# Ones and value copies handed to ScalarE, and a fifth buffer for projected units, in a six-stage decoder on one core

## The chip, the core and the metric

The kernel runs on one core of a Trainium2 chip. The metric is device time in microseconds (us), the median of several runs. Five engines work side by side, each through its own queue in order: TensorE (PE, with its weight loads as PEld), VectorE (DVE), ScalarE (ACT), GpSimd (POOL) and SyncE (SP), which here only starts transfers. They wait for one another through semaphores that are written out by hand. SBUF is the on-chip memory, PSUM the eight banks that TensorE writes into.

## What is computed

Two decoder layers over x of 2 x 1024 tokens and 256 features, 16 heads of 16 features, with a context of 77 tokens; all in float32:

```python
x = x + L0_attn(_layernorm(x))           # self attention, ternary weights, result rounded to 4 bits
x = x + L0_xattn(_layernorm(x), ctx)     # cross attention
x = x + L0_ffn(_layernorm(x))            # 8 experts, each token goes to one
x = x + L1_attn(_layernorm(x))           # self attention with rotary embedding, no biases
x = x + L1_xattn(_layernorm(x), ctx)     # cross attention
x = x + L1_ffn(_layernorm(x))            # three trees of 16 leaves give q, k, v of one attention

# L1_attn:
q, k, v = (proj(Wq), proj(Wk), proj(Wv))
q, k = _apply_rope(q, k, cos, sin)       # q * cos + rotated q * sin, the same for k
scores = einsum('bhqd,bhkd->bhqk', q, k) / sqrt(16)
out = einsum('bhqk,bhkd->bhqd', softmax(scores), v) @ Wo.T
```

## The kernel before

The six stages run one after the other (index 0 to 5; self attention is 0 and 3, cross attention 1 and 4, the experts 2, the trees 5). Each opens with a layer normalisation. VectorE gathers statistics per 128-token tile, ScalarE takes a square root (L895), VectorE makes the reciprocal and one correcting step (L1070 to L1077) and then writes 16 normalised tiles (L1079); TensorE turns them (L494) and ScalarE copies them out of PSUM (L907). The projections (L586) begin when all are turned.

An attention stage projects queries and keys in units of 128 features x 512 tokens (16 units in a self stage, 10 in a cross stage). TensorE projects a unit, ScalarE takes it out of PSUM. In the second self stage the unit is rotated first: ScalarE copies it (L935), GpSimd multiplies it by the cosine (L1548), TensorE applies the rotation (L713), VectorE multiplies by the sine and adds (L1182, L1184). Each unit is then split into a high and a low part of float32: ScalarE rounds the high part into a buffer `parts[u % PARTS]` (L925; L944 in the other attention stages), and the low part is the difference (GpSimd at L1537 in the second self stage, VectorE elsewhere). SP stores the buffer to memory (L1694) and later loads the units back per group of four heads into `q_stack` (L1727) and `k_stack` (L1731), in the layout that the scores need. With `PARTS = 4`, the rounding of unit u waits for the store of unit u - 4. SP's queue is in order too: store 0, 1, 2, 3, then the loads of group 0, which wait for the landing of those stores, then store 4 and a part of the next group's loads, and so on.

The softmax needs each row's maximum beforehand. TensorE computes score chunks for it (L574, three per step, two into banks 5 and 6 and one into bank 7), VectorE reduces them (L1139), and the row maxima, turned on TensorE (L557), go as extra rows into `q_stack` (L1164, L1165, and GpSimd's small transfers at L1579). In `k_stack` rows of ones stand against them, so that the score matmul (L649) subtracts the maximum by itself. GpSimd fills these ones ahead of each self stage: first the value tile `va` as a whole (L1520, its column of ones gives the softmax sums), then six blocks of `k_stack`, 32 partitions x 2048 (L1525). It starts with this in the second self stage when the experts' outputs have been added to x, because `va` and `k_stack` lie in the same arena of SBUF as the expert buffers; `k_stack` lies under the expert weights, `va` reaches further, under other expert buffers. VectorE, GpSimd and SP wait for all of them (`pool_marks`) before the projected units.

After the units come 16 value tiles: TensorE projects (L605, PSUM banks 0 and 1 in turn), VectorE copies the tile into `va` (L1227; with a bias it adds, L1225), and three score chunks and their maxima follow on TensorE and VectorE behind each tile. Only when all 16 copies are done do the 128 steps of the main loop begin: scores (L649), exponentials on ScalarE (L969), products with the values (L627), and further chunks for the maxima of later groups, at places that a fixed table of weights sets (`lead`).

In the experts' stage TensorE computes two matmul blocks per expert (L749 and L760) with ScalarE's Relu between them (L993); the results go to memory and GpSimd gathers them back per token (L1598); VectorE adds them to x (L1369).

Of the kernel before, what the change touches and what calls it, by code (L numbers as in the profile page):

```python
# [19 lines left out]
ALU = mybir.AluOpType  # L20
# [3 lines left out]
P = 128  # L24
B, S, D = 2, 1024, 256
# [30 lines left out]

PARTS = 4
CHUNKS = 32
# [108 lines left out]
def pool_marks(a):  # L167

    return {0: 7, 1: 8, 3: 15, 4: 16}[a.index]

# [40 lines left out]
def decoder_kernel(nc, d, out):  # L211
    ctx = ExitStack()
    with ctx:
# [207 lines left out]
        s_xback = sem("s_xback")  # L421
        s_pool0 = sem("s_pool0")
        ev = sem("dve_order")
        nv = [0]
# [467 lines left out]
        def _(act):  # L892
# [17 lines left out]
            def attention(a, s, o):  # L910
# [37 lines left out]
                if a.rope:  # L948
                    high_part(len(units(a)) - 1)

                if a.rope:
# [31 lines left out]
            def experts():  # L983
# [3 lines left out]
                for e in range(E_):  # L987
                    for ht in range(F_ // P):
                        u = e * (F_ // P) + ht
                        act.wait_ge(m["h"], u + 1)  # L990
                        if e >= 2 and ht == 0:
                            act.wait_ge(m["y"], 2 * (e - 1))
                        act.activation(hid[e % 2][:, ht, :], ps[:, 1 + u % 3, 0:C_], ACT.Relu,  # L993
                                       bias=ff_bias[:, u:u + 1]).then_inc(m["hev"], 1)

            def leaves():
# [64 lines left out]
        def _(dve):  # L1061
# [52 lines left out]
            def attention(a, s, o):  # L1114
# [105 lines left out]
                for t in range(B if a.cross else NT):  # L1220
                    dve.wait_ge(s["vpj"], o["vpj"] + t + 1)
                    dst = va[0:a.krows, t, 0:H * VW].rearrange("p (h n) -> p h n", n=VW)[:, :, 0:DH]
                    src = ps[0:a.krows, t % 2, 0:D].rearrange("p (h n) -> p h n", n=DH)
                    if a.bias:
                        ins = dve.tensor_tensor(dst, src, wts["bv"][0:a.krows, :].rearrange("p (h n) -> p h n", n=DH), ALU.add)  # L1225
                    else:
                        ins = dve.tensor_copy(dst, src)  # L1227
                    ins.then_inc(s["vev"], 1)
                    max_items(done[0] + a.fill)
# [282 lines left out]
        def _(pool):  # L1512
            for n in range(SUBLAYERS):
                if n in AT:
# [4 lines left out]
                    if n in (0, 3):  # L1519
                        pool.memset(va[:, :, :], 1.0).then_inc(s_pool0, 1)  # L1520
                        for i in range(6):

                            pool.wait_ge(s_pool0, 8 * (n // 3) + i + 1)
                            p = 32 + HALF * (i % 2)
                            pool.memset(k_stack[i // 2][p:p + 32, :, :].bitcast(F32), 1.0).then_inc(s_pool0, 1)  # L1525
# [98 lines left out]
        def _(sp):  # L1624
# [44 lines left out]
            for n in range(SUBLAYERS):  # L1669
                if n in AT:  # L1670
# [26 lines left out]
                    def load(gi, first=0, last=6):  # L1697
# [9 lines left out]
                        if first == 0:  # L1707
                            sp.wait_ge(s_pool0, pool_marks(a))
                        if a.cross and gi == 0:
                            for blk in range(6):  # L1710
# [204 lines left out]
```

## Time and profile before

| | us |
|---|---|
| median of 3 runs | 1887.86 |
| lowest, highest | 1885.28, 1896.14 |
| the profiled execution, whole | 1896.17 |
| its span, first to last instruction | 1894.0 |

| engine | busy us | share of the span |
|---|---|---|
| TensorE matmuls | 1516.7 | 80% |
| VectorE | 1180.9 | 62% |
| ScalarE | 875.2 | 46% |
| GpSimd | 302.3 | 16% |

The shares are averages over stages with different limits; the second self stage lies between about 900 and 1390 us. A row of the timeline gives the start, the busy time, the engine, the line of the kernel, what is written from what, how many instructions were merged, and in brackets the idle time of that engine just before, with what ended it. The chain is the work that ended last, followed back from the end: start, length, engine and line. The granted clock is the share of TensorE's full 2.4 GHz that the chip allowed; the lower level, 1.2 GHz, reads 0.5.

### The profile page before, as it was taken

Reading aid. Unit: us, or ns where it says so; the run is one execution under the profiler, and the core shown is the slowest. Engines: PE = TensorE matmul, PEld = TensorE weight load, DVE = VectorE, ACT = ScalarE, POOL = GpSimd, SP = SyncE. Lnnn points to the kernel's source line nnn. Section 1 sums busy time; section 2 is a strip of 40 time slices with the busy share of each in tenths; the row PEclk is TensorE's granted clock in tenths of the full one; section 3 lists DMA queues with packets and bytes.
Section 4 is the critical chain, followed back from the end, with each engine's and each line's share of the span. In section 5 each row is a group of like instructions: output and inputs, shape, how many; then the busy total and the mean of one; then the engine's idle time right before and its main releaser. Section 6 shows DMA issues by size and latency. Waiting matters only on the chain.

```text
span 1894.0 us, 23511 instructions
## 1 busy us (share of the span) xinstructions
PE 1516.7 (80%) x8319; PEld 825.8 (44%) x8319; DVE 1180.9 (62%) x2186; ACT 875.2 (46%) x1301; POOL 302.3 (16%) x362
## 2 busy tenths in 40 slices
PE   1799999998736882993779999999876873879898
PEld 1243333333523372882334333333352362767566
DVE  7378888996685461113777899988375483545333
ACT  1315777777422621221312777777732620557222
POOL 3000111100001103004740000001001103633300
PEclk7768999999966975997877999999996985989999
DMA  4740366600017232531380222220049227887200
GB/s 156 173 105 1 79 138 135 132 2 2 1 45 161 37 112 80 167 117 56 87 212 1 35 35 35 35 35 2 1 116 202 37 50 227 259 236 219 64 22 22
DMA packets 126979, 171.89 MB, mean 91 GB/s; under 512 B 22903, under 2 KB 92523, under 8 KB 126736
## 3 DMA queue, kind: packets, MB, share of 16 engines
q1 hardware_dynamic: 111440, 138.60, 30.9%
q0 software_dynamic: 15424, 31.80, 5.3%
q8 instruction: 67, 1.10, 0.3%
q14 instruction: 48, 0.39, 0.1%
HBM read 100.73 MB, written 69.29 MB: 90 GB/s over the span
## 4 chain that ended last, share of the span: by engine, by line
PE 55%; DVE 23%; issue 7%; DMA 7%; ACT 4%; POOL 2%; SPq 2%; POOLq 0%; DVEq 0%; ACTq 0%
PE ps L627 13%; DVE arena L1139 12%; PE ps L574 11%; PE ps L649 4%; PE ps L749 3%; PE ps L760 3%; PE ps L863 3%; PE ps L586 3%; PE ps L840 3%; PE ps L795 2%; ACT arena L969 2%; PE ps L605 2%; PE ps L803 2%; DMA arena<-leaf_in 2%; PE ps L494 1%
## 5 line engine op out<-in xcount | busy, mean ns | idle before, releaser
L1139 DVE TENSOR_REDUCE arena<-ps 128x2 f32<-128x1024 f32 (+2 forms) x800 | 675.2, 886 | 134.3 <-PE ps L574 79.7
L969 ACT ACTIVATE arena<-ps 128x1024 f32<-128x1024 f32 (+1 forms) x576 | 558.8, 1023 | 257.6 <-PE ps L649 255.7
L574 PE MATMUL ps<-k_stack,q_stack 48*128 48x512 f32 x1024 | 316.7, 496 | 64.6 <-DVE arena L1139 39.2
L627 PE MATMUL ps<-arena 128*32 128x512 f32 x2304 | 316.8, 622 | 4.0 <-ACT norm L961 2.5
L574 PEld LDWEIGHTS ps<-k_stack,q_stack 48*128 48x128 f32 x1024 | 129.0, 193 | 364.1 <-DVE arena L1139 309.6
L649 PE MATMUL ps<-q_stack,k_stack 50*128 50x512 f32 x1024 | 254.7, 436 | 5.9 <-ACT arena L969 3.5
L1579 POOL DMA_DIRECT2D q_stack<-arena x128 | 66.0, 522 | 741.1 <-DVEq L1168 717.7
L649 PEld LDWEIGHTS ps<-q_stack,k_stack 50*128 50x128 f32 x1024 | 128.8, 190 | 51.1 <-ACT arena L969 33.6
L494 PE MATMUL ps<-ident,norm 128*128 128x128 f32 x192 | 43.8, 393 | 109.0 <-DVE norm L1079 108.2
L627 PEld LDWEIGHTS ps<-arena 128*32 128x32 f32 x2304 | 46.2, 109 | 93.6 <-issue 69.2
L494 PEld LDWEIGHTS ps<-ident,norm 128*128 128x128 f32 x192 | 34.4, 214 | 116.3 <-issue 108.1
L993 ACT ACTIVATE arena<-ps,arena 128x256 f32<-128x256 f32 x64 | 30.3, 473 | 117.5 <-PE ps L749 117.5
L1453 DVE COPY arena<-ps 128x256 f32<-128x256 f32 x93 | 39.6, 426 | 65.2 <-PE ps L803 50.6
L586 PE MATMUL ps<-norm,arena 128*128 128x512 f32 x128 | 66.1, 654 | 14.3 <-DVE arena L1109 13.5
L785 PE MATMUL ps<-ident,arena 128*128 128x128 f32 x186 | 37.0, 283 | 41.1 <-DMA arena<-leaf_in 41.1
L795 PE MATMUL ps<-arena 128*128 128x128 f32 x372 | 61.7, 289 | 8.8 <-issue 6.4
L569 PE MATMUL ps<-arena 96*128 96x77 bf16 x512 | 39.2, 223 | 36.7 <-DMA arena<-q_parts 23.1
L1606 POOL DMA_INDIRECT leaf_in<-norm,arena x48 | 47.5, 989 | 102.8 <-DMA norm<-xn_d 88.5
L979 ACT ACTIVATE arena<-ps 128x256 f32<-128x256 f32 x64 | 24.5, 383 | 84.2 <-PE ps L683 84.2
L863 PE MATMUL ps<-arena 128*128 128x256 f32 x256 | 58.2, 379 | 2.8 <-DMA arena<-leaf_out,arena 2.0
L749 PE MATMUL ps<-arena 128*128 128x256 f32 x256 | 59.7, 394 | 0.8 <-DVE arena L1352 0.8
L840 PE MATMUL ps<-arena 128*128 128x512 f32 x128 | 58.9, 603 | 0.6 <-DVE arena L1453 0.6
(223 smaller groups left out, 2015.8 us busy)
## 6 DMA issues: line engine op xcount, KB each, us to landing
arena<-in_moe_w SPq DMA_DIRECT2D x16, 1024.0 KB, 7.9
q_stack<-q_parts SPq DMA_DIRECT2D x192, 64.0 KB, 5.6
k_stack<-k_parts SPq DMA_DIRECT2D x96, 128.0 KB, 6.2
leaf_in<-arena POOLq DMA_DIRECT2D x3, 4096.0 KB, 17.2
arena<-q_parts SPq DMA_DIRECT2D x96, 128.0 KB, 4.8
arena<-leaf_in SPq DMA_DIRECT2D x45, 256.0 KB, 3.7
leaf_out<-arena SPq DMA_DIRECT2D x45, 256.0 KB, 2.8
q_parts<-arena SPq DMA_DIRECT2D x16, 512.0 KB, 9.3
```

Source lines behind the costliest of these rows:

```text
L494: mm = pe.transpose(ps[:, u % 2, (k * 2 + t) * P:(k * 2 + t + 1) * P], xn[:, 2 * u + t, k * P:(k + 1) * P], ident[:, :])
L574: mm = pe.matmul(ps[:, bank + c - first, :], queries(a, gi, j, False, qc * CH + qt * P, P), keys(a, gi, j, False, kc * CH, CH), start=True ...
L586: mm = pe.matmul(ps[:, u % 2, 0:w], wts[which][:, k, hh * P:(hh + 1) * P], src[:, k, c:c + w], start=(k == 0), stop=(k == KD - 1))
L627: mm = pe.matmul(ps[32 * j:32 * j + 32, 4, :], va[:, t, h * VW:h * VW + 32], probs[n % 2][:, j, :], start=(kt == 0), stop=(kt == a.ktiles ...
L649: mm = pe.matmul(ps[0:a.krows, 2 * pr + j % 2, :], keys(a, gi, j, True, kt * P, a.krows), queries(a, gi, j, True, qc * CH, CH), start=True ...
L749: mm = pe.matmul(ps[:, 1 + u % 3, 0:C_], w1e[e % 3][:, k, ht * P:(ht + 1) * P], disp_t[e % 2][:, k, :], start=(k == 0), stop=(k == KD - 1))
L795: mm = pe.matmul(ps[:, 2 + b % 2, 0:P], wb1[b % 3][:, k, :], xb_t[b % 2][:, k, :], start=(k == 0), stop=(k == KD - 1))
L840: mm = pe.matmul(ps[:, 2 * (t % 2) + kc, :], fq_t[:, k, t * P:(t + 1) * P], fk_t[:, k, (t // 8) * S + kc * CH:(t // 8) * S + (kc + 1) * CH ...
L863: mm = pe.matmul(ps[:, 6 + t % 2, 0:D], f_pt[t % 2][:, kt, :], fv[:, (t // 8) * 8 + kt, :], start=(kt == 0), stop=(kt == S // P - 1))
L969: act.activation(probs[n % 2][0:a.krows, 2 * pr:2 * pr + 2, :], ps[0:a.krows, 2 * pr:2 * pr + 2, :], ACT.Exp, scale=scale)\
L1139: dve.tensor_reduce(dst, src, AX.X, ALU.max).then_inc(s["mfree"], 1)
L1579: pool.dma_start(q_stack[slot][p:p + 1, qc, :, :].bitcast(F32) .rearrange("p j (q n) -> p (j q) n", n=P), row_parts[8 * par:8 * par + 8, h ...
```

## The change

Three things change, and line numbers after the change are 1 to 14 higher.

First, the six blocks of ones in `k_stack` for the second self stage are no longer filled by GpSimd but copied by ScalarE, at the end of the experts' stage, when the last expert matmul is done (`m["y"]` at 16). A new semaphore `s_ones` counts them, and SP waits for it before it loads a group in the second self stage. GpSimd still fills `va` there, and in the first self stage both.

Second, in the stage without biases (the second self stage) ScalarE copies the 16 value tiles out of PSUM, after its last unit, and VectorE only reduces maxima there.

Third, `PARTS` is 5: the units of all attention stages go through five buffers, in the arena 4 KB a partition each.

```diff
-PARTS = 4
+PARTS = 5
 def pool_marks(a):
-    return {0: 7, 1: 8, 3: 15, 4: 16}[a.index]
+    return {0: 7, 1: 8, 3: 9, 4: 10}[a.index]
...
 # ScalarE, attention, after the last unit
+                if not a.bias:
+                    act.wait_ge(s_pool0, pool_marks(a))
+                    for t in range(NT):
+                        act.wait_ge(s["vpj"], o["vpj"] + t + 1)
+                        act.activation(va[:, t, 0:H * VW].rearrange("p (h n) -> p h n", n=VW)[:, :, 0:DH],
+                                       ps[:, t % 2, 0:D].rearrange("p (h n) -> p h n", n=DH), ACT.Copy)\
+                           .then_inc(s["vev"], 1)
...
 # ScalarE, experts, at the end
+                act.wait_ge(m["y"], 2 * E_)
+                for i in range(6):
+                    p = 32 + HALF * (i % 2)
+                    act.activation(k_stack[i // 2][p:p + 32, :, :].rearrange("p j (c n) -> p (j c) n", n=P),
+                                   ones[p:p + 32, :].unsqueeze(1).broadcast_to([32, 2 * S // P, P]), ACT.Copy)\
+                       .then_inc(s_ones, 1)
...
 # VectorE, attention
                 for t in range(B if a.cross else NT):
-                    dve.wait_ge(s["vpj"], o["vpj"] + t + 1)
...
-                        ins = dve.tensor_copy(dst, src)
-                    ins.then_inc(s["vev"], 1)
...
 # GpSimd, ahead of the self stages (n is the stage)
-                        for i in range(6):
+                        for i in range(6 if n == 0 else 0):
...
 # SP, load of a group
                             sp.wait_ge(s_pool0, pool_marks(a))
+                            if a.rope:
+                                sp.wait_ge(s_ones, 6)
```

On GpSimd, between the gather of the expert results (L1598) and the first product with the cosine (L1548), there stood before:

```order
L1598 DMA arena<-eo_d,arena 128x256 x16
L1520 MEMSET arena 128x4592
L1525 MEMSET k_stack_52 32x2048 x2
L1525 MEMSET k_stack_53 32x2048 x2
L1525 MEMSET k_stack_54 32x2048 x2
L1548 ISA
L1548 TENSOR_TENSOR arena<-arena 128x512 x2
```

and now:

```order
L1610 DMA arena<-eo_d,arena 128x256 x16
L1532 MEMSET arena 128x4592
L1560 ISA
L1560 TENSOR_TENSOR arena<-arena 128x512 x2
L1549 TENSOR_TENSOR arena<-arena 128x512
```

The six fills are gone from there. On ScalarE, from the last Relu of the experts to the first copies of units, there stood before:

```order
L993 ACTIVATE arena<-ps,arena 128x256 x64
L895 ACT_TABLE_LOAD
L895 ACTIVATE sd<-ve 128x16
L907 ACTIVATE norm<-ps 128x2x256 x8
L935 ACTIVATE arena<-ps 128x512 x2
```

and now, with the six copies ahead of the table load for the square root:

```order
L1001 ACTIVATE arena<-ps,arena 128x256 x64
L1006 ACTIVATE k_stack_52<-ones 32x2048 x2
L1006 ACTIVATE k_stack_53<-ones 32x2048 x2
L1006 ACTIVATE k_stack_54<-ones 32x2048 x2
L896 ACT_TABLE_LOAD
L896 ACTIVATE sd<-ve 128x16
L908 ACTIVATE norm<-ps 128x2x256 x8
```

The ones now stand ahead of the normalisation on an engine that waits for the experts' last matmul. On VectorE, at the first value tiles of the second self stage, there stood before (L1139 are maxima, L1227 a value copy):

```order
L1139 TENSOR_REDUCE arena<-ps 128x2
L1139 TENSOR_REDUCE arena<-ps 128x1
L1227 COPY arena<-ps 128x16x16
L1139 TENSOR_REDUCE arena<-ps 128x2
L1139 TENSOR_REDUCE arena<-ps 128x1
L1227 COPY arena<-ps 128x16x16
```

and now, to the end of the first group's maxima (L1153 are the maxima):

```order
L1153 TENSOR_REDUCE arena<-ps 128x2
L1153 TENSOR_REDUCE arena<-ps 128x1
L1153 TENSOR_REDUCE arena<-ps 128x2
L1158 TENSOR_TENSOR arena<-arena 128x4x2x2
L1153 TENSOR_REDUCE arena<-ps 128x1
```

The maxima keep their order and the 16 copies between them have moved to ScalarE, behind its last unit (`L955 ACTIVATE arena<-ps 128x16x16`).

## Rows read from the trace of the kernel before

**Rows 1.** chain, experts to second self stage: start, length, engine, line, how many

```profile
902.55 9.20 DVE norm L1079 x5
...
918.64 3.67 PE ps L586 x8
```

**Rows 2.** timeline, VectorE and GpSimd at the same place

```profile
896.49 3.93 POOL L1520 MEMSET arena<- 128x4592 f32 x1 [3.86 <-DVE x L1369]
...
898.98 1.47 DVE L1070 TENSOR_SCALAR ve<-mv 128x16 f32<-128x16 f32 x1
...
900.47 11.22 POOL L1525 MEMSET k_stack<- 32x2048 f32 x6
...
901.43 0.87 DVE L1076 TENSOR_SCALAR tmp_r<-tmp_r 128x16 f32<-128x16 f32 x1
...
902.55 12.84 DVE L1079 TENSOR_SCALAR norm<-x,mv,rstd 128x256 f32<-128x256 f32 x16
```

**Rows 3.** timeline, the same code ahead of the second cross stage

```profile
1396.65 0.17 DVE L1076 TENSOR_SCALAR tmp_r<-tmp_r 128x16 f32<-128x16 f32 x1
...
1397.07 5.26 DVE L1079 TENSOR_SCALAR norm<-x,mv,rstd 128x256 f32<-128x256 f32 x16
...
1405.36 1.29 PE L586 MATMUL ps<-own_w 128*128 128x154 f32 x8 [0.78 <-ACT norm L907]
```

**Rows 4.** timeline, TensorE in the second self stage, units and value tiles

```profile
966.61 0.73 PE L574 MATMUL ps<-k_stack,q_stack 48*128 48x512 f32 x3
...
988.22 2.07 PE L605 MATMUL ps<-arena,norm 128*128 128x256 f32 x4
...
991.38 2.07 PE L605 MATMUL ps<-arena,norm 128*128 128x256 f32 x4
...
1003.11 1.13 PE L605 MATMUL ps<-arena,norm 128*128 128x256 f32 x4
...
1004.17 1.06 PE L574 MATMUL ps<-k_stack,q_stack 48*128 48x512 f32 x3
...
1005.17 1.13 PE L605 MATMUL ps<-arena,norm 128*128 128x256 f32 x4
...
1017.46 0.29 PE L557 MATMUL ps<-ident,arena 128*32 128x128 f32 x1 [0.41 <-DVE arena L1139]
...
1019.99 1.15 PE L649 MATMUL ps<-q_stack,k_stack 50*128 50x512 f32 x4 [2.24 <-DVE arena L1227]
```

**Rows 5.** chain, one value tile at full clock

```profile
1002.96 1.73 DVE arena L1139 x2
...
1004.69 0.33 DVE arena L1227
```

**Rows 6.** timeline, last expert matmuls and the sine load

```profile
860.98 7.17 PE L760 MATMUL ps<-arena 128*128 128x256 f32 x32 [0.56 <-ACT arena L993]
...
904.69 0.43 SPq L1680 DMA_DIRECT2D arena<-in_c_sin  x1
```

**Rows 7.** timeline, what waits for transfers in the second self stage

```profile
954.23 1.19 PE L574 MATMUL ps<-k_stack,q_stack 48*128 48x512 f32 x3 [7.00 <-DMA k_stack<-k_parts]
...
956.02 0.63 ACT L925 ACTIVATE arena<-arena 128x512 fp32r<-128x512 f32 x1 [9.97 <-DMA q_parts<-arena]
```

**Rows 8.** issues of transfers: KB each, median us to landing

```profile
arena<-in_c_sin SPq DMA_DIRECT2D x1, 512.0 KB, 4.4
```

**Rows 9.** stretches: length, PE and PEld busy, PEclk (first two: L627 alone)

```profile
1120.00:1330.00 210.00, 84.61 (x640) 12.56 (x640) 1.00 0.23 28
...
1018.50:1044.00 25.50, 9.61 (x40) 1.00 (x40) 0.53 0.01 1
...
108.00:152.00 44.00, 43.94 (x103) 23.46 (x103) 32.49 (x48) 0.00 (x0) 2.76 (x5) 0.51 0.11 31
```

**Rows 10.** timeline, first L627 at the lower clock, first at full clock

```profile
1025.23 1.93 PE L627 MATMUL ps<-arena 128*32 128x512 f32 x8
...
1045.13 1.07 PE L627 MATMUL ps<-arena 128*32 128x512 f32 x8
```

More of the change, by code:

```diff
@@ L422, in decoder_kernel @@
         s_pool0 = sem("s_pool0")
+        s_ones = sem("s_ones")
         ev = sem("dve_order")
@@ L1220, in attention @@
                 for t in range(B if a.cross else NT):
-                    dve.wait_ge(s["vpj"], o["vpj"] + t + 1)
-                    dst = va[0:a.krows, t, 0:H * VW].rearrange("p (h n) -> p h n", n=VW)[:, :, 0:DH]
-                    src = ps[0:a.krows, t % 2, 0:D].rearrange("p (h n) -> p h n", n=DH)
                     if a.bias:
-                        ins = dve.tensor_tensor(dst, src, wts["bv"][0:a.krows, :].rearrange("p (h n) -> p h n", n=DH), ALU.add)
-                    else:
-                        ins = dve.tensor_copy(dst, src)
-                    ins.then_inc(s["vev"], 1)
+                        dve.wait_ge(s["vpj"], o["vpj"] + t + 1)
+                        dst = va[0:a.krows, t, 0:H * VW].rearrange("p (h n) -> p h n", n=VW)[:, :, 0:DH]
+                        src = ps[0:a.krows, t % 2, 0:D].rearrange("p (h n) -> p h n", n=DH)
+                        dve.tensor_tensor(dst, src, wts["bv"][0:a.krows, :].rearrange("p (h n) -> p h n", n=DH), ALU.add)\
+                           .then_inc(s["vev"], 1)
                     max_items(done[0] + a.fill)
@@ L1520, in _ @@
                         pool.memset(va[:, :, :], 1.0).then_inc(s_pool0, 1)
-                        for i in range(6):
-                            pool.wait_ge(s_pool0, 8 * (n // 3) + i + 1)
+                        for i in range(6 if n == 0 else 0):
+                            pool.wait_ge(s_pool0, i + 1)
                             p = 32 + HALF * (i % 2)
```

## The prediction

> **What bounds the kernel now.** One core, so the question is which wait ends last in each stage that the change touches. I read the chain of work that ended last for the stretch from the end of the experts into the second self stage, then the timeline of the same stretch, then the stretch in which the values are projected.
>
> The chain shows the gap between experts and second self stage as one thread: square root, normalisation, transposes, projections. In it the normalisation on VectorE (L1079) takes 9.20 us for its first five tiles [rows 1]. The timeline says why: from 900.47 to 911.69 GpSimd fills the six blocks of ones (11.22 us, L1525), and VectorE's 16 normalisations, which run in the same time, take 12.84 us; the small L1076 takes 0.87 us [rows 2]. The same code one stage later, with no GpSimd work beside it, takes 5.26 us and 0.17 us [rows 3]. So the fill is not waited for by any semaphore that matters (nobody needs the ones before the first scores); it slows the engine that the chain runs through.
>
> The value stage (L605 on TensorE, L1227 on VectorE) has two faces. At TensorE's lower clock a tile takes 991.38 - 988.22 = 3.16 us, TensorE without a gap; at full clock 1005.17 - 1003.11 = 2.06 us, of which TensorE needs 1.06 for the projection and the three score chunks behind it 1.00, though three chunks take only 0.73 where nothing holds them (the row at 966.61) [rows 4]. The chain runs through VectorE there: 1.73 us of maxima and 0.33 us of copy per tile, 2.06 together [rows 5]. After the last tile TensorE sits idle 2.24 us until the last copy [rows 4].
>
> **The change part by part.** *Six fills leave GpSimd.* From the first normalisation to the first projection it is 918.64 - 902.55 = 16.09 us now [rows 1, 2], and 1405.36 - 1397.07 = 8.29 us undisturbed [rows 3]: 7.80 us. L1076 gives 0.87 - 0.17 = 0.70 us. Sum 8.5 us, all on the chain. The bigger fill of the value tile (L1520, 3.93 us, to 900.42) stays, and with it the 1.47 us of L1070 [rows 2]; I count nothing there. If TensorE's transposes were at the lower clock throughout I would lose under 1 us of this; bounds 7.5 to 8.5.
>
> *The fills arrive on ScalarE.* They wait for the last expert matmul, 860.98 + 7.17 = 868.15 [rows 6]. ScalarE's copy of 512 elements a partition takes 0.63 us [rows 7]; four times the elements take at most four times that, 2.5 us, and six make 15.1: done by 883.3. ScalarE's next duty is the square root behind L1070, at 898.98 + 1.47 = 900.45 [rows 2]; 17 us of slack cover the copies and the table load now queued behind them. Cost 0. What else queues behind them on ScalarE is only that root; SP's new wait on the ones comes at the first load of the keys, long after. What is next to be late when the stage moves forward is the cosine and sine tables: SP issues the second at 904.69 after the first normalised tile [rows 6], which itself comes about 2 us earlier, and it lands in 4.4 us [rows 8], so at about 907; the first projection would stand at 910.1. Not late.
>
> *The value copies move to ScalarE.* VectorE loses 16 copies. At the lower clock TensorE is the bound and nothing changes. At full clock the tile loses VectorE's 0.33 us [rows 5] and is then held by 1.73 us of maxima on VectorE, or 1.06 + 0.73 = 1.79 us of TensorE [rows 4]; I take 1.80. Ten of the sixteen tiles ran so, the first five at the lower clock and the last to be counted apart: 10 x 0.26 = 2.6 us; bounds 0 and 3.3. The last copy stands behind VectorE's maxima and row work; on ScalarE it follows its projection at once, so the first scores start at 1017.75 and not 1019.99: 2.2 us [rows 4]. ScalarE's queue is empty until then, and its exponentials behind the copies need those same scores. Together 4.8 us, bounds 1 and 5.6.
>
> *Five buffers.* ScalarE's rounding of a unit waits for the store of the unit four before: in the second self stage from 946.05 until 956.02, 9.97 us [rows 7]. That looks like a prize, but TensorE itself waits until 954.23 for the first group's keys [rows 7], which SP loads only after the first four stores have landed, whatever the number of buffers. Behind that wait TensorE computes unit 11 before it needs anything from unit 10. The first self stage and the second cross stage have the same pair of waits, in the same order. So the cover is TensorE's wait on the load; were it gone, the stage would get nearly all of the 10 us. I take 0, with bounds of 1.8 us either way (956.02 - 954.23 for a gain; as much for a loss, because GpSimd's subtractions shift against VectorE's adds).
>
> Sum: 8.5 + 2.6 + 2.2 + 0 = 13.3 us. The profiled execution took 1896.17 us, so it would become 1882.9. That execution lies at the top of the runs shown (median 1887.86, highest 1896.14); since the result will be a median too, I take the 13.3 off the median: 1874.6 us, 0.7% faster.
>
> **The rivals.** All but the last two agree on the 8.5 us.
>
> *The clock does not fall at the start of the main loop.* From 1018.5 to 1044 the granted clock is 0.53, that is almost all at the lower level of 1.2 GHz, right behind the idle 2.24 us [rows 9]. Five steps of eight L627 matmuls pass in it, from 1025.23 to 1045.13 [rows 10], 3.98 us each; later 640 such matmuls, 80 steps, take 210 us [rows 9], 2.63 each. If the clock stays up because that gap is gone, 5 x 1.35 = 6.8 us more are gained: 1867.8 us. For it: the fall follows the gap. Against: a 1.17 us wait for the first exponential stays. The Trainium skill (TensorE: Matmul & The Clock Gate, section HAM oscillation) says that gaps in which TensorE has nothing to do bring its clock down and that the work behind them starts cold; by that rule this rival would be the forecast. The trace agrees only in part: between 108 and 152 the clock was down while TensorE was busy throughout [rows 9]. I give it 20%.
>
> *The whole value stage at the lower clock* (this one ends slower). In the first self stage the same tiles ran cold from 108 to 152, with TensorE busy 43.94 of 44 us [rows 9]. If the moved start puts the second stage there, eleven tiles that took 2.06 take 3.16: +12.1 us, and the 2.6 are lost: 12.1 - 8.5 - 2.2 = +1.4, 1889.3 us. It turns slower once ten of the eleven are cold. For it: nothing in the kernel sets the clock, and the first stage shows the state. Against: in the second stage the clock came back after five tiles. 12%.
>
> *The copies give nothing*, because the bank of the score chunks holds the tile at 2.06 and the first scores then wait for VectorE's maxima instead of its copy: 8.5 alone, 1879.4 us. For it: one pair of banks for wide chunks. Against: the 0.33 us stand on the chain itself. 13%.
>
> *The ones come late*, so that the change does not do what it says: should a copy of 32 x 2048 take more than (900.45 - 868.15) / 6 = 5.4 us, the square root waits; at 7.6 us all 13.3 are gone. No row of ScalarE suggests it. 2%.
>
> **How the numbers follow.** Forecast 45%, clock stays up 20%, copies give nothing 13%, cold value stage 12%, late ones 2%, and 8% for what I don't see, evenly around. The forecast's own range is 1871 to 1879 by the bounds of its terms. Runs of the same kernel differ by up to 11 us (1885.28 to 1896.14), so the range that should hold eight times in ten reaches from below the second case to above the third: 1863 to 1886; left out are the cold stage, the late ones and a little on either side. A measurement of this kernel can tell about 0.5%, 9.4 us, so faster means under 1878.4: nine tenths of the forecast (41%), the second case (20%), a third of the third (4%), half of the rest (4%): 69%. Slower means over 1897.3: 5%, from the late ones and the worst of the cold stage. The remaining 26% are the same.
>
> **What would show it.** The 16 normalisations of the second self stage at about 5.3 us in a row and the first projection about 8.3 us after the first of them; L1076 at 0.17; six ScalarE copies of about 2 us between 868 and 882 and the square root no later after its releaser than now; cosine work on GpSimd waiting for ScalarE, not for a load. In the value stage at full clock a tile near 1.8 us, and an idle of TensorE before the first scores of well under 1 us. For the buffers: ScalarE's long wait on a store gone or one unit later, and TensorE's wait for the keys as long as before. I am wrong if the normalisations still stretch, if the wait for the keys grows by what the stage gained, or if the stretches at the lower clock change by more than 10 us in either direction, which would drown the rest.

## The result and the profile after

The changed kernel took 1876.26 us (median of 20 runs, 1869.27 to 1890.06), the kernel before 1892.05 beside it (20 runs, 1879.43 to 1906.48): a ratio of 0.9928, 95% interval 0.9902 to 0.9954. A second comparison (experiment `after_again`) gave 0.9965, 0.9937 to 0.9993. Both say faster, by 0.1% to 1%; the 13.3 us of the forecast are 0.7%. The profiled execution has a span of 1870.4 us, the one before 1894.0: 23.6 us apart, more than the runs are. The first question is therefore what of these 23.6 us belongs to the change.

The place that the chain ran through comes first. This is the timeline of the changed kernel around the second self stage's normalisation, several engines in order of time (start, busy time, engine and line, what is written from what, count, idle time before it and what ended that). L1084, L1090 and L1093 are the lines that were L1070, L1076 and L1079.

```profile
857.01 11.57 ACT L1006 ACTIVATE k_stack<-ones 32x2048 fp32r<-32x2048 f32 x6 [7.26 <-PE ps L761]
885.35 3.93 POOL L1532 MEMSET arena<- 128x4592 f32 x1 [3.76 <-DVE x L1381]
887.84 1.47 DVE L1084 TENSOR_SCALAR ve<-mv 128x16 f32<-128x16 f32 x1
889.34 0.22 ACT L896 ACTIVATE sd<-ve 128x16 f32<-128x16 f32 x1 [19.46 <-DVE ve L1084]
890.29 0.17 DVE L1090 TENSOR_SCALAR tmp_r<-tmp_r 128x16 f32<-128x16 f32 x1
890.71 5.25 DVE L1093 TENSOR_SCALAR norm<-x,mv,rstd 128x256 f32<-128x256 f32 x16
898.69 3.67 PE L587 MATMUL ps<-norm,arena 128*128 128x512 f32 x8 [0.78 <-ACT norm L908]
901.52 1.27 POOL L1560 TENSOR_TENSOR arena<-arena 128x512 f32<-128x512 f32 x1 [12.24 <-ACT arena L936]
934.33 1.19 PE L575 MATMUL ps<-k_stack,q_stack 48*128 48x512 f32 x3 [7.05 <-DMA k_stack<-k_parts]
936.14 0.63 ACT L926 ACTIVATE arena<-arena 128x512 fp32r<-128x512 f32 x1 [7.12 <-DMA q_parts<-arena]
```

The six copies take 11.57 / 6 = 1.93 us each, and ScalarE still waits 19.46 us for VectorE before the square root. The normalisations take 5.25 us in place of 12.84 and the small L1090 0.17 in place of 0.87 [rows 2]; both now read as ahead of the second cross stage [rows 3]. From the first normalisation to the first projection it is 898.69 - 890.71 = 7.98 us, before 16.09. The fill that stayed (3.93 us) still holds L1084 for 1.47 us. GpSimd's cosine work waits for ScalarE (L936), not for a load. TensorE's wait for the first keys is 7.05 us, before 7.00 [rows 7]. ScalarE's long wait for a store is 7.12 us now and 9.97 before, and ends 936.14 - 934.33 = 1.81 us behind TensorE's wait, before 1.79 [rows 7].

Then the value tiles: the timeline of the changed kernel at full clock and at the end (chunks L575, values L606, maxima L1153, copies L955).

```profile
983.89 1.13 PE L606 MATMUL ps<-arena,norm 128*128 128x256 f32 x4
985.05 0.39 ACT L955 ACTIVATE arena<-ps 128x256 f32<-128x256 f32 x1 [1.66 <-PE ps L606]
985.50 3.68 DVE L1153 TENSOR_REDUCE arena<-ps 128x2 f32<-128x1024 f32 x4 [0.22 <-PE ps L575]
987.80 1.13 PE L606 MATMUL ps<-arena,norm 128*128 128x256 f32 x4
995.62 1.13 PE L606 MATMUL ps<-arena,norm 128*128 128x256 f32 x4
997.39 0.28 PE L558 MATMUL ps<-ident,arena 128*32 128x128 f32 x1 [0.21 <-DVE arena L1153]
997.63 0.72 PE L650 MATMUL ps<-q_stack,k_stack 50*128 50x512 f32 x4
```

A copy now follows its projection at once (983.89 + 1.13 = 985.02, and 985.05). Two tiles take 987.80 - 983.89 = 3.91 us, 1.96 each, where 2.06 stood [rows 4]; VectorE's maxima fill 3.68 of them. The 2.24 us ahead of the first scores are gone: from the start of the last value tile to the first scores it is 997.63 - 995.62 = 2.01 us. In the trace before it was 1019.99 - 1015.48 = 4.51 us [rows 4, and this row of the timeline]:

```profile
1015.48 1.13 PE L605 MATMUL ps<-arena,norm 128*128 128x256 f32 x4
```

Five tiles still ran at the lower clock first.

To say where the 23.6 us are, I took the same five distances in every trace, each as the difference of the starts of two rows (the first from the end of the experts' last matmul). A is from there to the first projection, B from the first chunk of scores to the first value tile, C from there to the first scores of the main loop, D from these to the next layer norm; the last column is the time at which the first self stage, which the ones and the copies do not touch, starts its main loop.

| kernel | buffers | A | B | C | D | first self stage |
|---|---|---|---|---|---|---|
| before | 4 | 50.49 | 24.33 | 41.43 | 375.50 | 151.97 |
| changed | 5 | 41.72 | 25.95 | 37.35 | 370.32 | 139.34 |
| after_again (the changed kernel) | 5 | 41.98 | 25.96 | 37.33 | 370.22 | 151.85 |
| ones_only | 4 | 41.84 | 25.79 | 40.95 | 368.38 | 139.09 |
| copies_only | 4 | 50.18 | 25.10 | 37.91 | 374.27 | 151.97 |
| buffers_only | 5 | 50.57 | 25.77 | 40.95 | 370.36 | 138.79 |
| after_four | 4 | 42.12 | 25.34 | 37.98 | 374.29 | 151.75 |
| half_fills | 4 | 45.73 | 26.60 | 40.94 | 371.42 | 139.08 |
| late_ones | 4 | 50.81 | 26.81 | 41.37 | 370.52 | 138.56 |
| best | 4 | 40.89 | 26.29 | 38.04 | 374.00 | 151.57 |
| best_five | 5 | 40.46 | 25.94 | 37.91 | 374.15 | 138.15 |
| two_pairs | 5 | 41.96 | 25.90 | 38.01 | 370.37 | 138.44 |
| early_table | 5 | 41.99 | 26.21 | 38.01 | 366.25 | 139.26 |
| best_all | 5 | 40.61 | 26.03 | 38.07 | 366.32 | 151.66 |

Of the 23.6 us, A gives 8.8 and C 4.1, B takes 1.6, and D gives 5.2. Another 12.9 come from the first self stage, which starts its layer norm at 11.9 us in both and the next one 533.75 us later before and 520.84 after; the stages not named are 5.7 us longer after, together. The last column shows what these 13 us are: the first scores of that stage stand at about 139 or at about 152 us, whichever kernel ran, and the changed kernel shows both. One stretch of three traces tells them apart (its bounds and length, PE, PEld, DVE, ACT and POOL busy, PEclk, DMA share, GB/s). The kernel before:

```profile
105.00:140.00 35.00, 34.11 (x81) 17.96 (x80) 26.36 (x38) 0.30 (x1) 2.29 (x4) 0.55 0.23 61
```

The changed kernel:

```profile
105.00:140.00 35.00, 31.67 (x116) 16.41 (x114) 34.50 (x54) 1.04 (x2) 3.23 (x6) 1.00 0.24 67
```

The changed kernel again, in after_again:

```profile
105.00:140.00 35.00, 34.15 (x80) 18.07 (x80) 26.24 (x39) 0.06 (x1) 2.29 (x4) 0.55 0.27 65
```

The granted clock is 0.55 or 1.00 there. So 13 us of the difference of the two profiles are a matter of the clock's history in a stage that the ones and the copies leave alone. The changed kernel shows both histories; of the kernel before there is one trace, but ones_only, half_fills and late_ones, which leave its first self stage as it is, stand at 139 us. These 13 us are no part of the change.

### The profile page after: what moved, and what is told of

The parts are those of the page before. It is cut to its first block, busy times and chain, and to the rows that moved or that the text cites. A ratio compares the mean times of both kernels' runs of the same rounds, so it can differ in the third digit from the quotient of the medians.

```text
span 1870.4 us, 23532 instructions
## 1 busy us (share of the span) xinstructions
PE 1501.3 (80%) x8319; PEld 816.0 (44%) x8319; DVE 1168.4 (62%) x2170; ACT 893.1 (48%) x1323; POOL 291.1 (16%) x356
## 4 chain that ended last, share of the span: by engine, by line
PE 52%; DVE 23%; issue 8%; DMA 7%; ACT 4%; POOL 3%; SPq 2%; POOLq 0%; ACTq 0%; DVEq 0%
PE ps L628 13%; DVE arena L1153 13%; PE ps L575 10%; PE ps L650 4%; PE ps L864 3%; PE ps L761 3%; PE ps L750 3%; PE ps L587 3%; PE ps L841 3%; ACT arena L977 2%; PE ps L796 2%; PE ps L804 2%; PE ps L495 1%; DMA arena<-leaf_in 1%; DVE x L1282 1%
## 5 line engine op out<-in xcount | busy, mean ns | idle before, releaser
L1153 DVE TENSOR_REDUCE arena<-ps 128x2 f32<-128x1024 f32 (+2 forms) x800 | 675.0, 886 | 143.0 <-PE ps L575 83.4
L575 PE MATMUL ps<-k_stack,q_stack 48*128 48x512 f32 x1024 | 312.5, 485 | 65.9 <-DVE arena L1153 39.1
L575 PEld LDWEIGHTS ps<-k_stack,q_stack 48*128 48x128 f32 x1024 | 126.5, 187 | 363.6 <-DVE arena L1153 309.9
```

The lines of the kernel that those rows point to most:

```text
L575: mm = pe.matmul(ps[:, bank + c - first, :], queries(a, gi, j, False, qc * CH + qt * P, P), keys(a, gi, j, False, kc * CH, CH), start=True ...
L1153: dve.tensor_reduce(dst, src, AX.X, ALU.max).then_inc(s["mfree"], 1)
```

## The experiments

The theory: six fills on GpSimd stretch VectorE's work at the head of the stage (8.5 us); the value copies give their VectorE time back at full clock and at the end; buffers give nothing. Rivals: the copies give nothing because the banks of the score chunks hold the tile; buffers free ScalarE and give the 10 us that it waits; and the gain is not the engine of the fills but their bytes or their time.

**One part alone, and all but one.** `ones_only` is the kernel before with this and nothing else of the change (and the marks of GpSimd's counter to suit):

```
+                act.wait_ge(m["y"], 2 * E_)
+                for i in range(6):
+                    p = 32 + HALF * (i % 2)
+                    act.activation(k_stack[i // 2][p:p + 32, ...], ones[p:p + 32, ...], ACT.Copy).then_inc(s_ones, 1)
-                        for i in range(6):
+                        for i in range(6 if n == 0 else 0):
+                            if a.rope:
+                                sp.wait_ge(s_ones, 6)
```

> Only the six blocks of ones move to ScalarE; four buffers, VectorE copies the values. Theory: GpSimd's fills held VectorE up, and that is all this part does. The 16 normalisations of the second self stage then take 5.3 us together (12.84 before), the stretch from the end of the experts' last matmul to the first projection 41.7 us (50.5 before), everything behind it as before; in all 8.8 us less, ratio 0.9953. Rival: the normalisation got faster for the same reason but what follows waits for something else (the tables, the keys): then the wait of TensorE for the first keys grows above 7.0 us and the gain is under 4 us.

`copies_only` has the loop of value copies on ScalarE and no longer on VectorE:

```
+                if not a.bias:
+                    act.wait_ge(s_pool0, pool_marks(a))
+                    for t in range(NT):
+                        act.wait_ge(s["vpj"], o["vpj"] + t + 1)
+                        act.activation(va[:, t, ...], ps[:, t % 2, ...], ACT.Copy).then_inc(s["vev"], 1)
-                    else:
-                        ins = dve.tensor_copy(dst, src)
```

> Only the 16 value copies of the second self stage move to ScalarE; the fills stay on GpSimd, four buffers. Theory: from the first value tile to the first scores 37.4 us instead of 41.4, of which some 2.5 us behind the last tile and the rest in the pitch of tiles at full clock, 1.96 us instead of 2.06; in all 4 us less, ratio 0.998, provided as many tiles run at the lower clock as before. Rival: the copies give nothing and the shorter stretch of the changed kernel came from the clock alone: then the idle before the first scores stays at 2.2 us and the pitch at 2.06.

`buffers_only` is one line, `PARTS = 5` in place of 4; `after_four` is the changed kernel with that line back at 4.

> Only PARTS is 5. Theory: TensorE waits for the first group's keys as long as before (12.0 us in the first self stage, 7.0 in the second), and between these keys and the first value tile of the second self stage 1.6 us are lost (26.0 us instead of 24.3), because VectorE's adds now meet GpSimd's work more often: the six adds there take 8.0 us together instead of 6.1. Ratio 1.000 to 1.001. Rival: the fifth buffer changes the first self stage for good, whose value tiles ran at full clock in the changed kernel (first scores 12.6 us earlier): then this kernel is 10 to 13 us faster, ratio 0.994, and its first scores stand at about 139 us, not 152.

> The changed kernel with PARTS back at 4: ones and value copies on ScalarE alone. Theory: 8.8 + 4 = 12.8 us less than before, ratio 0.993, the six adds behind the first keys at 6.1 us as before the change, and the stretch from those keys to the first value tile 24.3 us. Rival (the fifth buffer carries the gain of the first self stage): ratio 0.998 or above, the first scores of the first self stage at 152 us.

Measured, ratios to the kernel before: ones_only 0.9983 (0.9950 to 1.0017), copies_only 0.9984 (0.9956 to 1.0012), buffers_only 1.0015 (0.9982 to 1.0049), after_four 0.9972 (0.9942 to 1.0002). By time no part alone can be told from nothing. Two of the forecast ratios lie outside their intervals: the rival of buffers_only, 0.994, and the theory of after_four, 0.993. These two runs also seemed to bear out the rival that the fifth buffer brings the first self stage to full clock, for its first scores stand at 138.79 us with five buffers and at 151.75 with four. The other rows of the table contradict it: ones_only, half_fills, late_ones have four buffers and 139, after_again and best_all have five and 152. The table also decides where the times cannot. A is 50.18 to 50.57 in the three traces with all fills on GpSimd, and 41.72 to 42.12 in the six with the blocks of ones copied early by ScalarE and the value tile's fill still on GpSimd; the means are 50.41 and 41.94, so the first part is worth 8.5 us. C is 40.94 to 41.43 with the copies on VectorE and 37.33 to 38.07 with them on ScalarE. Neither shows anything of the buffers. B was expected at 26.0 in buffers_only and has 25.77; after_four, expected at 24.3, has 25.34.

**Is it GpSimd, and only while it fills?** `half_fills` is ones_only with three blocks on either engine (and the counts that are waited for to suit); `late_ones` is ones_only with the six copies issued behind the square root, so that they run while VectorE normalises.

```
half_fills:
-                for i in range(6):
+                for i in range(3, 6):
-                        for i in range(6 if n == 0 else 0):
+                        for i in range(6 if n == 0 else 3):
late_ones:
                 act.activation(sd[:, :], ve[:, :], ACT.Sqrt).then_inc(s_ln["ln_sd"], 1)
+                if n == 3:
+                    act.wait_ge(m["y"], 2 * E_)
+                    for i in range(6):
+                        p = 32 + HALF * (i % 2)
+                        act.activation(k_stack[i // 2][p:p + 32, ...], ones[p:p + 32, ...], ACT.Copy).then_inc(s_ones, 1)
```

> Ones only, four buffers, but three of the six fills stay on GpSimd behind its fill of the value tile, the other three go to ScalarE. Theory: a fill on GpSimd stops one VectorE instruction of the normalisation for about its own length, so the 16 normalisations take about 9 us, half way between 5.3 and 12.8, with at most three of them over 1 us. Rival: the delay comes once, at the start of the fills, whatever their number: then 12 us or 5.3 us.

> Ones only, four buffers, but ScalarE writes its six blocks right behind the square root of the second self stage, so that they run at the very time at which GpSimd's fills ran before. Theory: what held VectorE up is a thing it shares with GpSimd alone, so the 16 normalisations still take 5.3 us; the first projection is late all the same, since ScalarE's copies of the turned tiles queue behind 11.6 us of ones: from the end of the experts to the first projection about 51 us. Rival: any engine that fills SBUF beside the normalisation slows it (bandwidth, or the same region): then the normalisations take 9 to 13 us here too.

One run each, 1881.0 and 1885.35 us, which tell nothing by themselves. The timeline of half_fills:

```profile
891.48 5.54 POOL L1532 MEMSET k_stack<- 32x2048 f32 x3
893.55 8.13 DVE L1086 TENSOR_SCALAR norm<-x,mv,rstd 128x256 f32<-128x256 f32 x16
```

The timeline of late_ones:

```profile
890.27 11.57 ACT L901 ACTIVATE k_stack<-ones 32x2048 fp32r<-32x2048 f32 x6
891.40 5.26 DVE L1087 TENSOR_SCALAR norm<-x,mv,rstd 128x256 f32<-128x256 f32 x16
901.86 1.09 ACT L915 ACTIVATE norm<-ps 128x512 f32<-128x512 f32 x2
```

Six fills cost the normalisation 12.84 - 5.26 = 7.58 us, three cost 8.13 - 5.26 = 2.87. That is less than half, and 8.13 is less than the 9 us expected, because the fills begin before the normalisation does: beside it lie 900.47 + 11.22 - 902.55 = 9.14 us of fills in the kernel before [rows 2] and 891.48 + 5.54 - 893.55 = 3.47 us here. For each us of fill beside it the normalisation pays 0.83 us in both. How it pays is seen in single rows of the kernel before:

```profile
906.07 1.83 POOL L1525 MEMSET k_stack<- 32x2048 f32 x1
906.09 1.97 DVE L1079 TENSOR_SCALAR norm<-x,mv,rstd 128x256 f32<-128x256 f32 x1
```

This normalisation starts just behind the start of a fill and ends 0.16 us behind its end. Five of the 16 are stretched so in the kernel before (1.73 to 1.97 us) and two in half_fills; those without a fill beside them take 0.40. Not all work of VectorE is held up: the 16 aggregates (L1068) take 1.17 us in the kernel before, all of it beside the bigger fill, and 1.17 in `best` (below), where no fill is there. The rows that stretched here are those named TENSOR_SCALAR. The same meeting remains in the first self stage: there 1.58 us of the fills lie beside the normalisation, and it takes 6.63 us, 1.37 more than 5.26.

In late_ones the same blocks are written to the same place in nearly the same time (11.57 us, GpSimd 11.22) all through the normalisation, and VectorE does not notice: 5.26 us. So it is GpSimd beside VectorE, not the writing. The Trainium skill (SBUF — State Buffer, section Who interferes with whom) says that VectorE's second pair of ports is GpSimd's too and that whichever engine takes it first keeps it for a whole instruction, while ScalarE's ports are its own. The rows agree: 1.97 us beside a fill of 1.83 on GpSimd, and no delay beside ScalarE's copies. late_ones also shows that the place matters: its turned tiles wait behind the copies on ScalarE until 901.86, and A is 50.81 us, all of the gain lost.

**The fill that stayed.** `best` is after_four with the value tile's block of ones filled by VectorE behind the experts; `best_five` is the same with five buffers.

```
+                dve.memset(va[:, :, :], 1.0).then_inc(s_pool0, 1)
                 for i in range(4):
                     dve.wait_ge(m[f"get{i}"], 16 * 4)
-                    if n in (0, 3):
+                    if n == 0:
                         pool.memset(va[:, :, :], 1.0).then_inc(s_pool0, 1)
```

> The changed kernel with four buffers, and the fill of the value tile for the second self stage moved too: VectorE fills it at the end of the experts, where it waits some 10 us for the first gathered rows. Theory: L1070 falls from 1.47 to 0.17 us because no fill of GpSimd is left beside the normalisation; from the end of the experts to the first projection 40.5 us, 1.3 us less than with the ones alone; ratio 0.993. Rival: VectorE's fill is longer than its idle time or is held up by GpSimd's gathers, and the additions to x start late: then the stretch is 42 us or more.

> The changed kernel, five buffers, with the value tile's block of ones also filled elsewhere: by VectorE behind the experts, in place of GpSimd. From the experts' last matmul to the first projection 40.9 us (41.7 with the fill on GpSimd). From the first scores to the next layer norm: theory that five buffers bring this stretch to 370 us where the copies are on ScalarE (370.3 and 370.2 in two traces with five, 374.0 to 374.3 in three with four): 370. Rival, that this is chance: 374. Ratio to the kernel before by the theory 0.992, by the rival 0.994.

Timeline of best:

```profile
869.97 3.88 DVE L1378 MEMSET arena<- 128x4592 f32 x1 [0.90 <-issue]
899.37 0.17 DVE L1084 TENSOR_SCALAR ve<-mv 128x16 f32<-128x16 f32 x1
```

The 1.47 us of L1084 are 0.17 again, and A is 40.89, 40.46 and 40.61 us in the three kernels that have this edit, 41.94 on average with the fill on GpSimd. Ratios: best 0.9942 (0.9903 to 0.9981), best_five 0.9956 (0.9927 to 0.9985). The other question of best_five fell the other way: D had been 370 us in both traces of the changed kernel and 374 in the three with the copies and four buffers, which looked like five buffers at work. With five buffers best_five has 374.15. The buffers do not decide that.

**The same kernel again.**

> The changed kernel once more, on the same chip as the two before it. Theory: by the stretches that the change touches, 8.6 us less ahead of the second self stage, 3.5 to 4 us less in its value stage and about 0.7 us lost behind the first keys: 11.7 us, ratio 0.994. Rival: with the first self stage at full clock by the change itself: ratio 0.988 or below.

The ratio is 0.9965 (0.9937 to 0.9993): the theory's 0.994 lies inside the interval, the rival's 0.988 outside. The first self stage stands at 151.85 us in place of 139.34, and A to D lie within 0.3 us of the first trace.

**What holds the value tile.** `two_pairs` is the changed kernel with a second pair of banks for every second wide pair of chunks:

```
+SECOND = range(20, 40, 4)
+            self.items = [(*it[:4], 2) if n in SECOND else it for n, it in enumerate(self.items)]
```

and with two waits of TensorE that keep these banks apart from the turned units before and the scores after.

> The changed kernel with a second pair of banks (2 and 3, which the projections have left by then) for every second wide pair of score chunks from item 20 to item 36, in the second self stage. Theory: the changed tile is held by one pair of banks for wide chunks, since the next wide pair is written only behind the maxima that read the last one and a projection that stands in between; VectorE's own work is 3.68 us for two tiles and it idles 0.23 besides. With the second pair a tile at full clock goes from 1.96 to about 1.85 us and VectorE's idle of 0.22 us goes where the second pair is used. Rival: TensorE's own work holds the tile (1.06 us of projection and 0.88 to 1.05 of chunks): it stays at 1.95. The whole time moves by less than 2 us either way, which one run cannot tell.

One run, 1873.98 us. Its tiles alternate 2.19 and 1.72 us: 1.96 still, and VectorE's idle of 0.36 for two tiles is larger than before. My theory that the wide banks hold the tile falls. Timeline of two_pairs, one single chunk behind its wait and the maxima:

```profile
984.34 0.50 PE L581 MATMUL ps<-k_stack,q_stack 48*128 48x512 f32 x1 [0.20 <-DVE arena L1161]
986.38 3.55 DVE L1161 TENSOR_REDUCE arena<-ps 128x2 f32<-128x1024 f32 x4 [0.36 <-PE ps L581]
```

The pitch is the one that the rival named, but TensorE is not full either: it idles 0.20 us in two tiles, waiting for VectorE, while VectorE idles 0.36 waiting for TensorE. The chain of the changed kernel (start, length, engine and line) shows the loop in which they wait for each other:

```profile
983.46 0.50 PE ps L575
983.96 1.06 PE ps L606 x4
985.02 0.45 PE ps L575 x2
985.47 0.02 issue
985.50 1.83 DVE arena L1153 x2
987.33 0.04 issue
987.37 0.50 PE ps L575
```

In the code the single chunks of a row of scores all use one bank. The next of them (0.50) starts only once VectorE has read that bank; behind it in TensorE's order stand a value tile (1.06) and the next pair (0.45), and then VectorE's maxima of the pair and of the single chunk (1.83): 987.37 - 983.46 = 3.91 us for two tiles. The chain of two_pairs has the same steps with the same lengths. So what the chain names is the bank of the single chunks; a second one for them was not tried, and that it holds the tile is argued from the chain, not shown.

**The clock at the start of the main loop.** `early_table` is the changed kernel with one small exponential ahead of the value copies:

```
+                    act.activation(sd[:, 0:1], ident[:, 0:1], ACT.Exp)
                     act.wait_ge(s_pool0, pool_marks(a))
```

> The changed kernel with one exponential of 128x1 ahead of the value copies on ScalarE, so that the load of its table (1.28 us) no longer stands between the first scores and the first exponential of the second self stage. Expected of the table itself: the first exponential starts about 0.5 us after the first scores start, in place of 1.9 (1.3 us gained), and the value tiles keep their pitch. Theory of the first rival (TensorE's clock falls at the start of the main loop because it has nothing to do there): the granted clock of the first 20 us of the loop rises from 0.66 towards 1. Other theory (the fall has another cause): it stays within 0.55 to 0.75.

One run, 1865.45 us. The timeline of ScalarE in the changed kernel:

```profile
998.21 1.28 ACT L977 ACT_TABLE_LOAD   x1 [1.04 <-PE ps L650]
999.50 3.85 ACT L977 ACTIVATE arena<-ps 128x1024 f32<-128x1024 f32 x4
```

The same in early_table:

```profile
960.52 1.28 ACT L952 ACT_TABLE_LOAD   x1
961.81 0.20 ACT L952 ACTIVATE sd<-ident 128x1 f32<-128x1 f32 x1
997.61 3.77 ACT L978 ACTIVATE arena<-ps 128x1024 f32<-128x1024 f32 x4 [1.02 <-PE ps L650]
```

The first exponential starts 997.61 - 997.01 = 0.60 us after the first scores, before it was 999.50 - 997.63 = 1.87. Then the granted clock of the first 30 us of the loop (bounds and length, PE busy, PEclk, DMA share, GB/s). The changed kernel:

```profile
997.63:1007.63 10.00, 8.65 (x34) 0.64 0.01 2
1007.63:1017.63 10.00, 9.72 (x48) 0.68 0.01 2
1017.63:1027.63 10.00, 9.28 (x64) 1.00 0.00 0
```

best_five, which copies_only, after_four and best resemble to 0.01:

```profile
998.03:1008.03 10.00, 8.37 (x34) 0.67 0.01 2
1008.03:1018.03 10.00, 9.95 (x42) 0.50 0.01 2
1018.03:1028.03 10.00, 9.46 (x55) 0.81 0.00 0
```

early_table:

```profile
997.01:1007.01 10.00, 9.40 (x53) 0.83 0.01 2
1007.01:1017.01 10.00, 8.92 (x59) 1.00 0.01 2
1017.01:1027.01 10.00, 9.12 (x62) 1.00 0.01 2
```

In early_table the clock still falls, but it is back within ten microseconds, in the changed kernel within twenty, in best_five within thirty; D is 366.25, 370.32 and 374.15 us. `best_all`, which is best_five with two_pairs and early_table, repeats it: 0.83, 1.00 and 1.00 in the same stretches and a D of 366.32.

> best_five, two_pairs and early_table together. If each does what it should: 0.8 us for the fill, about 1 us for the tiles, 1.3 us for the table, 3 us less than the changed kernel and a ratio to the kernel before of 0.991. If the tiles and the clock give nothing: ratio as of best_five within 0.001.

best_all measured 0.9914 (0.9882 to 0.9947), median 1875.8 against 1887.4 beside it. The ratio came out as forecast, but by luck, for its parts did not: the tiles gave nothing (C is 38.07), and D gave 4 us where 1.3 were counted for the table. That is the lowest ratio of the study, and its interval overlaps that of the changed kernel (0.9902 to 0.9954): that it is faster than the kernel before is shown, that it is faster than the changed kernel is not. What the rows show of it against the changed kernel are 1.1 to 1.4 us at A and 4 at D.

## Why the prediction was right, and where it was not

It forecast 1874.6 us, 13.3 under the median; measured were 1876.26 and, by the ratios, 13.6 us (0.72% of 1887.9) in one comparison and 6.6 in the other; what sets these two apart is told in the last section, and that the first lies so near the forecast is in part luck. The two profiles differ by more, for reasons that are not the change's. By rows, A gives 8.5 us and C 3.3 (41.13 on average in the five traces with the copies on VectorE, 37.85 in the nine with them on ScalarE): 11.8 in place of 13.3. The range that the prediction calls its own, 1871 to 1879, does not come out of the bounds of its terms: these add up to 6.7 to 15.9 us and give 1872.0 to 1881.2.

**The fills, forecast 8.5 us: 8.5.** Both terms came as worked out: the normalisations at 5.25 us and L1090 at 0.17. The bigger fill, counted at nothing, did keep its 1.47 us. TensorE's wait for the keys did not grow by what was gained (7.00 to 7.05), and the tables of cosine and sine were not late.

**The ones on ScalarE, forecast 0: 0.** 1.93 us each, under the bound of 2.5, and 19.46 us of slack left. late_ones shows what it costs without that cover: about 9 us.

**The value tiles at full clock, forecast 2.6 us: about 1.0.** This is the step that failed, a term of the sum that was mis-sized. The tile "is then held by 1.73 us of maxima on VectorE, or 1.06 + 0.73 = 1.79 us of TensorE" took the larger of two engines' work as the pitch. The tile came out at 1.96, so ten tiles give 10 x 0.10. VectorE's maxima are 1.83 us, not 1.73: the chain [rows 5] had cut off the piece that overlapped the copy, which the timeline of the same place shows.

```profile
1002.88 1.81 DVE L1139 TENSOR_REDUCE arena<-ps 128x2 f32<-128x1024 f32 x2
```

The rest is time in which either engine waits for the other; that the bank of the single chunks closes this loop is argued from the chain and not shown. The third rival, that a bank of the score chunks holds the tile, names a cause of that kind, but with too large an effect: it left the tile at 2.06 and gave the tail nothing.

**The tail, forecast 2.2 us: 2.5** (4.51 to 2.01). The first scores follow a copy on ScalarE that is done long before.

**Five buffers, forecast 0: no gain seen.** buffers_only 1.0015, and ScalarE's wait ended 1.81 us behind TensorE's as it had ended 1.79 behind it: the cover that was named, TensorE's wait for the keys, stands. A loss is not excluded. B is 25.8 to 26.2 us in all seven traces with five buffers and 24.3 to 26.8 in the seven with four; 24.33 of the kernel before is the lowest, and whether the other 1.6 us between the two profiles are the buffers' or that trace's luck stays open.

**The clock.** The first rival's forecast, that it stays up once the 2.24 us gap is gone, did not come true: the gap went and the clock fell, to means of 0.64 and 0.68 in the first twenty microseconds. What goes with the gap is when it falls. These are the first 2.8 us behind the first scores (engines and columns as for the first self stage above), in the kernel before and in the changed kernel:

```profile
1019.99:1022.79 2.80, 2.00 (x7) 1.10 (x7) 1.18 (x2) 1.98 (x2) 1.76 (x4) 0.52 0.04 6
997.63:1000.43 2.80, 1.72 (x8) 0.67 (x7) 2.62 (x5) 2.21 (x3) 1.12 (x3) 1.00 0.00 1
```

The granted clock of this stretch is 0.50 to 0.52 in all five traces with the copies on VectorE, which have the gap, and 1.00 in all nine with them on ScalarE, which do not. So without the gap the fall comes later, but it comes. What the prediction held against the rival, the wait for the first exponential that stays, is where the experiment bears: early_table took the table load out of that wait, TensorE's wait for the exponential went from 1.06 to 0.42 us, and both traces with that edit show the clock back within ten microseconds and 4 us less in D than the changed kernel, of which 1.3 are the load itself. The Trainium skill (TensorE: Matmul & The Clock Gate, section HAM oscillation) puts such falls down to gaps in which TensorE has nothing to do; its own case is one of waits for transfers, longer than either gap here. The traces agree in part: the fall comes early where the gap ahead of the first scores is there, and is short where the gap behind them is shorter, but neither the change nor early_table prevents it. The trace of ones_only fits less well: its table load stands where it stood, its clock reads 0.54 and then 1.00, and D is 368.38. So the load's part was seen twice, and something else has a part too. The second rival, the value stage at the lower clock throughout, appeared in none of the fourteen traces of the second self stage; in the first one, six of fourteen had it.

## What to carry to other kernels

Read the engines beside the chain, not only those in it: here the dearest step was long because another engine, with nothing due, was busy at the same time; and the mend was to give that work to an engine that stood idle some thirty microseconds earlier. When an engine is relieved, do not take the larger of two engines' work as the new pitch; follow the loop of who frees whose buffer over two rounds, and take durations from the timeline rather than from the chain, which cuts off what overlaps. Where two profiles differ by more than the medians do, compare them stage by stage, with a stage that the change does not touch as a control.

## What the runs showed that was not expected

The first self stage has two histories of TensorE's clock, 139 or 152 us until its main loop, in one and the same kernel. They show in the times: the twelve runs of best_all lie at 1863.1 to 1869.3 (six) and at 1882.3 to 1894.2 (six), with nothing in the 13 us between. In the fourteen traced runs the mean granted clock of the whole run tells the two apart: 0.894 to 0.903 with 139 us, 0.881 to 0.888 with 152. Sorted by it (a bound of 0.893, set between the two), the changed kernel has a median of 1874.1 us in the upper group (17 runs of both comparisons) and 1885.7 in the lower (15); the kernel before, as it ran beside the experiments and in part on other chips, has 1883.4 (52) and 1896.6 (24, without one of 1910.0). Like with like the change is thus worth 9.3 and 10.9 us; a bound of 0.892 would give 10.2 and 12.5. The first comparison had 13 of 20 runs of the changed kernel in the upper group and the second 4 of 12, which goes with its smaller gain. What decides which one an execution takes was not found; the start of the stage, 11.9 us after the first instruction, is the same to 0.2 us in all. In the slower one TensorE is busy for 34.11 of 35 us at a granted clock of 0.55, so hardly a gap is there that could keep the clock down.

The start of the second main loop has at least three histories as well, worth 366 to 375 us in D; only the shortest goes with an edit in every trace that has it.
